# Holding back transfers while a convolution band is spread, and smaller reorderings in the prologue of a fused S4 + LoRA block

### What does this kernel compute?

```python
# u: (1, 8192, 4096) f32
x = u
x = x + layernorm(s4(layernorm(x)))          # S4: long convolution over the last axis, plus D*u
x = x + layernorm(lora_ffn(layernorm(x)))    # dense 4096x4096, plus a gated and a shared LoRA, rank 32

def s4(u):
    K = kernel_from(Lambda, p, q, Vc @ Bp, Ct, exp(log_step), L=4096)   # from a 64-state system
    n = 2 * L
    return irfft(rfft(u, n) * rfft(K, n), n)[..., :L] + D[0] * u

def lora_ffn(x):     # per core: one gate row
    A_eff, B_eff = einsum('bn,nri->bri', gate, lora_A), einsum('bn,nor->bor', gate, lora_B)
    return x @ kernel + bias + (x @ A_eff.T) @ B_eff.T + (x @ A_shared.T) @ B_shared.T
```

### What was edited?

Three of the transfers that were issued ahead of the band now wait until the band has landed (`d_band`): the load of the third input tile, the last of the four `lora_a` loads, and the four `lb0` loads (with the first weight groups behind them on the same queue). Weight groups 2 to 7 are issued at other places of GpSimd's loop; groups 4 and 5 wait for the transposing DMA of tile 0, and groups 6 and 7 for that of tile 1. The last of the filler matmuls in each squaring step is 256 columns wide, not 512. LN1's last small operations for tile 0 move one squaring earlier, and the eight small `ghl` operations leave the squaring loop and stand behind the evictions of the first tile's transposes, ahead of `tb`.

```diff
@@ SyncE
-            s.dma_start(out=xb[2][:, :], in_=u[2 * P:3 * P, :]).then_inc(d_u[2], 16)
...
             for r, src in [(0, bhi), (1, blo)]:
                 s.dma_start(out=bias_scr[r:r + 1, :].rearrange("1 (p c) -> p c", p=P), in_=src[:, :]).then_inc(d_bias, 16)
+            s.wait_ge(d_band, 16)
+            s.dma_start(out=xb[2][:, :], in_=u[2 * P:3 * P, :]).then_inc(d_u[2], 16)
             s.wait_ge(d_bias, 48)
@@ GpSimd
-            for k in range(4):
+            for k in range(3):
                 load_lora_a(k)
-            for k in range(4):
-                g.dma_start(out=lb0[:, LB0 * k:LB0 * k + LB0], in_=lora_bt[P * k:P * k + P, 0:LB0]).then_inc(d_lb0, 16)
...
             norm1(0)
+            g.wait_ge(d_band, 16)
+            load_lora_a(3)
+            for k in range(4):
+                g.dma_start(out=lb0[:, LB0 * k:LB0 * k + LB0], in_=lora_bt[P * k:P * k + P, 0:LB0]).then_inc(d_lb0, 16)
...
+            def load_w0(k):
+                for j in (2 * k, 2 * k + 1):
+                    g.dma_start(out=lbuf[:, GW * j:GW * j + GW], in_=wblock(0, j)).then_inc(d_w[j], 16)
+
             for i in range(TT + 1):
-                if i < NG // 2:
-                    for j in (2 * i, 2 * i + 1):
-                        g.dma_start(out=lbuf[:, GW * j:GW * j + GW], in_=wblock(0, j)).then_inc(d_w[j], 16)
+                if i == 0:
+                    load_w0(0)
                 if i >= 1:
                     norm2(i - 1)
                 if i + 1 < TT:
                     norm1(i + 1)
+                if 1 <= i <= 2:
+                    g.wait_ge(d_tr2, 16 * i)
+                if i <= 2:
+                    load_w0(i + 1)
@@ TensorE
-            def keep_busy(count):
+            def keep_busy(count, last=CH):
 
                 for _k in range(count):
-                    t.matmul(out=pax[:, :], lhsT=tra[:, 3 * CH:3 * CH + P], rhs=tra[:, 3 * CH:4 * CH], start=True, stop=True)
+                    w = CH if _k + 1 < count else last
+                    t.matmul(out=pax[:, 0:w], lhsT=tra[:, 3 * CH:3 * CH + P], rhs=tra[:, 3 * CH:3 * CH + w], start=True, stop=True)
...
-                    keep_busy(1 if 7 <= i <= N_XO else 2)
+                    keep_busy(1 if 7 <= i <= N_XO else 2, 256)
@@ VectorE
-                if i == 12:
+                if i == 11:
                     ln1_finish(0)
...
-                if 12 <= i < 16:
-                    k = i - 12
-                    v.tensor_scalar(out=ghl[:, NS * k:NS * k + RANK], in0=sel, scalar1=gq[:, k:k + 1], scalar2=None,
-                                    op0=OP.mult).then_inc(v_g, 1)
-                    v.wait_ge(v_g, 2 * k + 1)
-                    v.scalar_tensor_tensor(out=ghl[:, NS * k + RANK:NS * k + NS], in0=sel, scalar=gq[:, k:k + 1],
-                                           op0=OP.mult, in1=ghl[:, NS * k:NS * k + RANK], op1=OP.subtract).then_inc(v_g, 1)
...
             for g_i in (1, 3, 5, 7):
                 v.wait_ge(t_tr, g_i + 1)
                 v.tensor_copy(out=trout(0, g_i), in_=tr_bank0[1][:, :]).then_inc(v_tr, 1)
+            for k in range(4):
+                v.tensor_scalar(out=ghl[:, NS * k:NS * k + RANK], in0=sel, scalar1=gq[:, k:k + 1], scalar2=None,
+                                op0=OP.mult).then_inc(v_g, 1)
+                v.wait_ge(v_g, 2 * k + 1)
+                v.scalar_tensor_tensor(out=ghl[:, NS * k + RANK:NS * k + NS], in0=sel, scalar=gq[:, k:k + 1],
+                                       op0=OP.mult, in1=ghl[:, NS * k:NS * k + RANK], op1=OP.subtract).then_inc(v_g, 1)
             v.wait_ge(t_tb, 1)
             v.tensor_copy(out=tb[:, :], in_=pxo[:, :]).then_inc(v_tb, 1)
```

### Where does the old version spend its time?

How to read it: one execution, slowest core, us unless ns; L and a number is a source line. 1 busy time by engine, 2 the same in 40 slices (tenths; PEclk the granted TensorE clock), 3 DMA queues, 4 the chain that set the end, 5 groups by cost and what they waited for, 6 DMA issues and landing times.

```text
span 715.1 us, 10379 instructions; the slowest of 8 cores (709.7 to 715.1 us)
## 1 busy us (share of the span) xinstructions
PE 619.0 (87%) x3587; PEld 318.6 (45%) x3587; DVE 264.7 (37%) x619; ACT 220.2 (31%) x505; POOL 139.6 (20%) x123
## 2 busy tenths in 40 slices
PE   7965357589778989999999999999999999999960
PEld 3733235356555544444344444444444444444420
DVE  5655697779768520001100300300110523244442
ACT  2113566666756630001300300200120423133332
POOL 3030743754474222100111100120000000000000
PEclk9998698799989999999999999999999999999995
DMA  7999499999863663999999995699993599999996
GB/s 186 257 171 144 135 235 226 255 272 245 274 192 102 136 205 59 157 160 157 195 184 165 209 153 95 135 160 161 172 253 106 119 310 268 274 257 289 284 264 215
DMA packets 60281, 140.05 MB, mean 196 GB/s; under 512 B 36579, under 2 KB 37028, under 8 KB 55588
## 3 DMA queue, kind: packets, MB, share of 16 engines
q1 hardware_dynamic: 48950, 96.78, 47.7%
q0 software_dynamic: 11136, 42.47, 39.4%
q10 hardware_dynamic: 144, 0.13, 0.1%
HBM read 129.26 MB, written 44.06 MB: 242 GB/s over the span
## 4 chain that ended last, share of the span: by engine, by line
PE 51%; DVE 20%; DMA 17%; issue 6%; ACT 5%; SPq 0%; DVEq 0%; ACTq 0%
PE pffn L649 27%; DMA fr<-f_scr 11%; PE pffn L685 5%; DVE ya L893 5%; DVE xb L912 5%; PE pffn L656 4%; DVE x1a L983 3%; PE pconv L551 3%; DVE bnst L804 3%; PE pff L589 2%; PE pax L464 2%; DVE x1b L983 2%; DMA band<-kz 2%; DMA x1a<-x_scr 2%; ACT tra L1068 1%
## 5 line engine op out<-in xcount | busy, mean ns | idle before, releaser
L649 PE MATMUL pffn<-lbuf,n2fm 128*128 128x512 bf16 x896 | 194.2, 379 | 0.6 <-DMA lbuf<-wk 0.5
L649 PEld LDWEIGHTS pffn<-lbuf,n2fm 128*128 128x128 bf16 x896 | 87.5, 98 | 107.0 <-issue 2.0
L685 PE MATMUL pffn<-w,n2fm 128*128 128x512 bf16 x512 | 113.1, 379 | 0.0
L952 DVE TENSOR_SCALAR_CACHE_REDUCE fst<-pffn 128x512 f32<-128x512 f32 x32 | 22.1, 691 | 213.1 <-PE pffn L660 213.1
L403 POOL TENSOR_SCALAR n1b<-xb,rs,nb 128x1024 bf16<-128x1024 f32 x32 | 66.9, 2100 | 106.4 <-DVE ds L817 106.4
L1093 ACT ACTIVATE fjunk<-fst 128x512 bf16<-128x512 f32 x32 | 20.2, 630 | 209.6 <-DVE fst L952 209.6
L685 PEld LDWEIGHTS pffn<-w,n2fm 128*128 128x128 bf16 x512 | 50.0, 98 | 60.5
L525 PE MATMUL ptr<-eyeb_s,n1b 128*128 128x128 bf16 x240 | 26.7, 242 | 50.4 <-ACT n2fm L1010 34.5
L444 POOL DMA_DIRECT2D lbuf<-wk x40 | 21.2, 530 | 216.9 <-PE pffn L649 158.8
L589 PE MATMUL pff<-lbuf,n2fm 128*128 128x512 bf16 x256 | 58.2, 387 | 3.7 <-ACT axb L1014 3.7
L1113 ACT ACTIVATE fr<-fr,nbf,rsf 128x1024 f32<-128x1024 f32 x32 | 37.1, 1229 | 70.2 <-DMA fr<-f_scr 69.3
(11 more groups left out here) (195 smaller groups left out, 606.9 us busy)
## 6 DMA issues: line engine op xcount, KB each, us to landing
lbuf<-wk POOLq DMA_DIRECT2D x48, 512.0 KB, 15.6
xb<-u SPq DMA_DIRECT2D x8, 2048.0 KB, 13.8
x_scr<-xb SPq DMA_DIRECT2D x8, 2048.0 KB, 7.7
f_scr<-fst SPq DMA_DIRECT2D x40, 256.0 KB, 8.7
x1a<-x_scr SPq DMA_DIRECT2D x5, 2048.0 KB, 11.3
fr<-f_scr SPq DMA_DIRECT2D x8, 1280.0 KB, 13.2
y<-x1a SPq DMA_DIRECT2D x20, 512.0 KB, 5.9
w<-wk POOLq DMA_DIRECT2D x16, 512.0 KB, 18.4
```

Source lines behind the costliest of these rows:

```text
L649: i = t.matmul(out=pffn[t2][:, :], lhsT=fmcol(f, t2), rhs=lbuf[:, 512 * f:512 * f + 512], start=(f == 0), stop=False)
L685: t.matmul(out=pffn[n % 8][:, :], lhsT=fmcol(f, t2), rhs=wsrc[:, 512 * f:512 * f + 512], start=(f == 0), stop=False)
```

### How long did it take before?

| | |
|---|---|
| median time (3 runs) | 711.52 us (711.27 to 712.28) |
| profiled execution: own time, span of its slowest core | 716.65 us, 715.1 us |
| TensorE busy | 619.0 us (87% of the span) |
| VectorE busy | 264.7 us (37%) |
| ScalarE busy | 220.2 us (31%) |
| GpSimd busy | 139.6 us (20%) |
| chain that ended last, shares | PE 51%, DVE 20%, DMA 17%, issue 6%, ACT 5% |
| the same chain, DMA band<-kz | 2% |
| mean DMA rate | 196 GB/s |

### What was predicted before the run?

Taken as bound by the chain through band and `tb`, then VectorE, ScalarE and TensorE: `tb` at 52.4 us instead of 58.62 us gains 6.2 us, less a few tenths for contention, giving 705.5 us, range 703.5 to 708.5 us.

### Did it help?

Run time went down by 0.72%.

| | before | after |
|---|---|---|
| median time | 711.46 us (4 runs, 711.27 to 712.28) | 706.09 us (4 runs, 705.75 to 708.02) |
| profiled execution: own time, span of its slowest core | 716.65 us, 715.1 us | 705.75 us, 704.2 us |
| mean granted TensorE clock, median core of each die | 0.948 and 0.946 | 0.950 and 0.949 |

The ratio is 0.9928, with a 95% interval of 0.9908 to 0.9947: the change makes the kernel 5 us faster. The profiled execution of before was 5 us above its median, so the 11 us between the two spans overstate the gain.

A forecast was written before the change was run, and what follows sets the result against it.

The forecast's parts named there:

- The band's DMA is slow because it shares the engines with the bulk loads: Spreading DMA ahead of `tb`: most of its 11.73 us is sharing engines with loads now held back; landing 9 us sooner.
- The band lands about 3 us after its issue: Spreading DMA after the change: about 3 us, beside a similar-sized 144 KB transfer that landed in 2.4 us early on.
- The squaring loop gives 1.5 us: Squaring loop: taking all eight `ghl` operations out, with narrower fillers, brings the tap row about 1.5 us sooner.
- two of the `ghl` operations were slow only beside GpSimd's work: Squaring loop: two took 1.08 and 1.07 us beside GpSimd's LN1, against 0.25 us for a later one.
- VectorE ends last, with `tb` near 52.4 us: Ahead of `tb`: VectorE evicts until 50.2 us, then eight `ghl` operations take some 2.2 us, until 52.4 us.
- The shift reaches the end, less a few tenths: Tiles and dense layer after `tb`: its 6.2 us gain should reach the end, allowing a few tenths for tile 0 contention.
- The waits on the transposing DMAs are priced at zero, as those have about landed there: Weight loads in GpSimd's loop: the new waits stand where the transposing DMAs have about landed, so cost zero.
- The rival, a lower clock in the squaring loop from narrower fillers: Squaring loop: TensorE's clock falls to 1.2 GHz, roughly 11 us of matmuls double, time 717 us; chance of slower 0.04.

### Why the prediction came out right, and which of its steps missed

**The main cause.** The kernel went from 711.46 to 706.09 us because the eviction of the convolution's band matrix `tb`, without which nothing can be convolved, starts 6.5 us sooner (58.62 to 52.11 us in the profiled cores, 7.0 us in the mean of all eight). With 33 filler matmuls put ahead of it, so that it started at 59.2 us again (mean of the cores, as in the kernel before) and all else stayed as changed, the kernel was back at its old time, with a ratio of 1.0013 (0.9982 to 1.0044). Two things bring the start forward: the loads held back, which take the band's DMA from 11.73 to 6.5 us, and the shorter squaring loop, which issues it 1.6 us sooner in the profiled cores (46.06 to 44.49 us), 2.3 us in the mean of all. With the loads put back alone, the band took 12 us again, `tb` started at 57.5 us in place of 52.1 us (means), and the kernel gained 2.1 us (0.2 to 4.0 us) in place of 5.

**The condition.** Where the weight groups are issued in GpSimd's program, the gain is there only because they wait for the transposing DMAs. With those waits alone removed, the kernel was 2.4% slower than before, 17 us, and with the hold alone added to the kernel before, without the waits, 1.4% slower, 10 us (two executions). The waits are not the only way: with all eight groups issued at once, some 35 us ahead of the first transposing DMA, and no wait, the ratio was 0.9942, against 0.9938 for the whole change on the same chip.

Point by point:

- *The band's DMA is slow because it shares the engines with the bulk loads: right.* During its 11.73 us GpSimd's queue took 94.8% of the DMA engines' time before; with that queue empty the band took 6.5 us, and with the loads put back 12 us again. Sharing was 5.2 us of the 11.73 us, less than the 9 us forecast.
- *The band lands about 3 us after its issue: missed.* The term was sized by a 144 KB load from memory that landed in 2.4 us. The band, 128 rows of 1 KB spread from one partition, took 6.5 us with nothing beside it; neither its size nor the quiet queues told that. It cost the sum nothing, since the band landed at 51.0 us and the fillers ran until 51.5 us, but only half a microsecond of slack was left where 4 us had been reckoned. That so large a miss did not move the start was in part luck.
- *The squaring loop gives 1.5 us, and two of the `ghl` operations were slow only beside GpSimd's work: right.* The issue of the band moved by 1.57 us in the profiled cores (2.3 us in the mean of all), and all eight operations later took about a quarter of a microsecond each. How much of this the narrower fillers gave was not measured apart. The two operations of 1.08 and 1.07 us ran at 37.10 and 39.46 us, within GpSimd's LN1 of 35.73 to 40.50 us; those of 0.25 us ran behind it or just as it began. That agrees with the Trainium skill, GPSIMD Engine Reference, section Specifications (its row on the SBUF interfaces), which has GpSimd and VectorE contend when a VectorE instruction reads two SBUF inputs.
- *VectorE ends last, with `tb` near 52.4 us: right.* It was 52.11 us, with the path as described, evictions, eight small operations, `tb`.
- *The shift reaches the end, less a few tenths: right in size, loose in its reason.* The ratio of 0.9928 is 5.1 us of 711.5 us (0.9908 to 0.9947, 3.8 to 6.5 us), the medians differ by 5.4 us. On the way it was not constant: in the mean of the cores the end of tile 2 was 9.8 us earlier, that of tile 5 5.2 us, the last dense matmul 6.5 us.
- *The waits on the transposing DMAs are priced at zero, as those have about landed there: missed, and this was the one step with weight.* The forecast time does not show the miss, since the changed kernel has the waits. The step was read from the old order in time: before, GpSimd reached the weight loads at 107.45 us, when the transposes' last packets had just moved (the DMA landed at 108.06 us), so a wait there seemed idle. But the change moves the compute 7 us ahead and the transposing DMA by 1 us only (88.74 to 87.75 us), as the held loads delay the store ahead of it (8.6 to 15.6 us until the next load could go). GpSimd then comes 6.18 us too early, and the wait takes up just that. As a cost it is indeed near nothing, because the LN2 behind it waits for the same DMA: without the new wait, in a core whose transposing DMA landed in time, that LN2 still waited 6.61 us. But without it the core that was hit worst had a transposing DMA of 54 us, where the longest of each core took 16.4 to 18.9 us with the wait, and ended at 729.3 us, while a core that missed the collision ended at 700.9 us. In a forecast the wait is no cost of zero but the guard of the other half's gain.
- *The rival, a lower clock in the squaring loop from narrower fillers: did not come.* The granted clock stayed at 2.4 GHz there in every core (1.00 from 16 to 43 us); its squaring matmuls took 0.46 us as before.

**What stays open.** Why the tiles give back some of their lead was not isolated. The clock fits it: the convolution of tile 3 ran mostly at 2.4 GHz before and to a larger part at 1.2 GHz after. The windows (us, busy time and instructions by engine, granted clock, DMA share, GB/s) around it, first before, then after:

```profile
134.00:148.00 14.00, 13.26 (x137) 10.16 (x138) 10.71 (x27) 10.63 (x31) 4.36 (x3) 0.85 1.04 225
```

```profile
126.00:140.00 14.00, 12.61 (x107) 9.15 (x108) 9.41 (x24) 10.06 (x29) 5.07 (x4) 0.75 1.05 252
```

In both, TensorE had been nearly idle for the 7 to 8 us before the stretch (0.58 us busy). The convolution of tile 4 had 1.00 of full clock before and 0.88 after. Tile 0 went the other way, 0.84 before and 1.00 after: before, TensorE had stood 4.8 us waiting for the band, and after, its fillers ran until the band was there. No run held the clock fixed, so this is an argument, not a result.

It is likewise open why a transposing DMA stretched to 54 us in one core and stayed at 19 us in another. The two runs that have the hold and no waits give an outline. While the small packets of the first transposing DMA moved, GpSimd's queue carried 1.05 to 1.10 MB in eleven of their sixteen cores, and there the longest transposing DMA took 28 to 57 us; in the other five it carried 0.33 MB or less, and it took 17 to 20 us. But a longer overlap may be effect as much as cause, and the bytes alone do not decide it: with all weights issued early it was 1.15 to 1.82 MB, and 30 to 33 us.

### What carries over to other kernels?

A small transfer that everything waits for should find empty DMA queues; look at what else the engines moved while it was under way, and hold back whatever is needed only later. Then ask where the held transfers, and the compute that now runs ahead, meet the next sensitive transfer: an order in time that held by luck before needs a wait after. Size a transfer by a row of the same kind (source, packet size), not of the same bytes, and when a change has two parts, price each with the other one missing.

### What did the runs show of the hardware that was not expected?

- A transposing DMA beside loads on GpSimd's queue (here f32 weights converted to bf16) can slow to a crawl: 54 us in place of 16 to 19 us, with the engines counted as 91.7% busy for its queue and 47 GB/s moved in all. That it takes the conversion was not tested. The Trainium skill, DMA: Bandwidth & Descriptors, section Rules for kernel authors, says that a transpose next to ordinary DMAs needs nothing, beside its rule that two transposes must be serialised. No run here bears on two transposes at once. For the time the measurement differs and decides: without the wait the kernel was 17 us slower than before, with it 5 us faster.
- It stretched in some cores and not in others of the same execution (spans of 700.9 and 729.3 us), where the kernel before kept its cores within 709.7 to 715.1 us.
- Spreading one partition's row over 128 partitions, 128 KB in packets of 1 KB, took 6.5 or 6.6 us on otherwise idle engines, in all cores and in every run with the hold; a 144 KB load from memory took 2.4 us.
